# Seven instead of three strips of a graph attention layer with their two units side by side

### What is the reference?

```python
h = jnp.maximum(_layernorm(x, axis=-1), 0.0)
Wh = jnp.einsum('bnf,hfd->bhnd', h, W)
ei = jnp.einsum('bhnd,hd->bhn', Wh, a1)
ej = jnp.einsum('bhnd,hd->bhn', Wh, a2)
e = ei[:, :, :, None] + ej[:, :, None, :]
e = jnp.where(e > 0, e, ALPHA * e)
e = jnp.where(adj[None, None] > 0, e, MASK_VAL)
att = jax.nn.softmax(e, axis=-1)
h = jnp.einsum('bhij,bhjd->bhid', att, Wh)
x = x + jax.nn.elu(h.transpose(0, 2, 1, 3).reshape(B, N, H * hs))
```

### Which lines change?

`WIDE` goes from 3 to 7: strips 3 to 6 also go piece by piece with both units, and strip 7 alone goes unit by unit. VectorE's reductions of both units of strips 0 to 6 stand at slot 8V + 1, behind the next strip's first piece; before, units 4 and 5 stood at 17 and 19 and unit UN from 6 on at 4 UN + 3, where units 14 and 15 still stand.

```diff
-WIDE = 3
+WIDE = 7
...
-REDUCE_AT = (1, 1, 9, 9, 17, 19)
+REDUCE_AT = tuple(8 * (UN // 2) + 1 for UN in range(2 * 7))
```

### What does the profiler show before the change?

How to read it: one execution, slowest core, us unless ns; L and a number is a source line. 1 busy time by engine, 2 the same in 40 slices (tenths; PEclk the granted TensorE clock), 3 DMA queues, 4 the chain that set the end, 5 groups by cost and what they waited for, 6 DMA issues and landing times. The chain is left out here.

```text
span 551.1 us, 11419 instructions; the slowest of 8 cores (545.2 to 551.1 us)
## 1 busy us (share of the span) xinstructions
PE 523.6 (95%) x4621; PEld 353.6 (64%) x4621; DVE 432.5 (78%) x659; ACT 378.2 (69%) x443; POOL 361.7 (66%) x251
## 2 busy tenths in 40 slices
PE   8989899998999999999999999779999999999993
PEld 7777544333444334433353337669999999999993
DVE  4976977776788877888778835689999889988754
ACT  3563677665757678587765752289999879999811
POOL 0134575778968989789898983077713668857641
PEclk9989999999899999999999999889999999999997
DMA  7985035555444455354522230140011102100022
GB/s 175 329 122 176 2 80 118 149 124 117 117 118 122 124 145 153 82 147 122 131 70 70 51 102 17 39 78 2 2 40 39 29 11 41 24 16 3 1 72 82
DMA packets 44756, 47.43 MB, mean 86 GB/s; under 512 B 12128, under 2 KB 28320, under 8 KB 44704
## 3 DMA queue, kind: packets, MB, share of 16 engines
q1 hardware_dynamic: 40336, 46.44, 32.8%
q10 hardware_dynamic: 4368, 0.27, 0.6%
HBM read 44.04 MB, written 2.39 MB: 84 GB/s over the span
## 5 line engine op out<-in xcount | busy, mean ns | idle before, releaser
L1618 PE MATMUL psA<-xy,ring_p 128*128 128x195 bf16 x1024 | 174.0, 248 | 3.6 <-DVE ring_p L1500 3.1
L1618 PE MATMUL psA<-xy,ring_s 128*128 128x195 bf16 x1024 | 173.9, 248 | 0.0
L1444 ACT ACTIVATE ring_s<-eiB,xr 128x1024 int8<-128x1024 f32 x112 | 118.0, 1133 | 0.0
L1618 PEld LDWEIGHTS psA<-xy,ring_p 128*128 128x128 fp8e4 x1024 | 99.6, 97 | 5.6 <-issue 2.4
L895 DVE SCALAR_TENSOR_TENSOR e_hi<-psS,mask 128x1024 f32<-128x1024 f32 x72 | 87.1, 1217 | 18.9 <-PE psS L1130 18.8
L1618 PEld LDWEIGHTS psA<-xy,ring_s 128*128 128x128 fp8e4 x1024 | 99.7, 97 | 0.0
L778 ACT ACTIVATE e_hi<-e_hi 128x1024 f32<-128x1024 f32 x72 | 74.5, 1054 | 35.0 <-DVE e_hi L895 34.0
L536 POOL TENSOR_TENSOR e_sums<-e_hi 128x1024 f32<-128x1024 f32 x30 | 71.7, 2398 | 13.8 <-ACT e_hi L778 12.5
L778 ACT ACTIVATE e_sb<-e_sb 128x1024 f32<-128x1024 f32 x56 | 57.9, 1053 | 32.6 <-DVE e_sb L895 32.5
L895 DVE SCALAR_TENSOR_TENSOR e_sb<-psS,mask 128x1024 f32<-128x1024 f32 x56 | 67.9, 1218 | 14.2 <-PE psS L1130 14.2
L536 POOL TENSOR_TENSOR e_sums<-e_sb 128x1024 f32<-128x1024 f32 x24 | 57.2, 2387 | 21.7 <-ACT e_sb L778 21.5
(11 more groups left out here) (181 smaller groups left out, 783.1 us busy)
## 6 DMA issues: line engine op xcount, KB each, us to landing
rb_nrm<-reciprocals SPq DMA_DIRECT2D x64, 256.0 KB, 4.1
xr<-adjT SPq DMA_DIRECT2D x24, 512.0 KB, 4.7
eiB<-ei_between SPq DMA_DIRECT2D x7, 512.0 KB, 6.8
wh<-x SPq DMA_DIRECT2D x4, 512.0 KB, 8.7
e_sb<-adjT SPq DMA_DIRECT2D x1, 2048.0 KB, 18.1
rb_nrm<-adjT SPq DMA_DIRECT2D x1, 2048.0 KB, 22.9
xr<-x SPq DMA_DIRECT2D x4, 512.0 KB, 4.7
out<-o_sb SPq DMA_DIRECT2D x4, 512.0 KB, 2.9
```

Source lines behind the costliest of these rows:

```text
L1444: ins = act.activation(ring_s[:, n % RING, k, :], row, ACT.Sign, bias=ejb[:, KC * c + k, hd:hd + 1])
L1618: ins = pe.matmul(psA[:, i % BANKS, br * PARTS * XW:(br + 1) * PARTS * XW], part[:, n % RING, k, tt * TW + j * P:tt * TW + (j + 1) * P], x ...
```

### What were the times without the change?

| | before |
|---|---|
| median of 3 runs | 552.79 us |
| the profiled execution: its own time / its span | 552.95 us / 551.1 us |
| second layer's products (slowest core) | about 370 to 542 us |
| TensorE busy in 505 to 520 us, matmuls | 15.00 of 15.00 us, 180 |
| ScalarE busy in 505 to 520 us | 14.94 us |
| VectorE busy in 505 to 520 us | 13.29 us |
| granted TensorE clock, mean of the cores | 0.982 to 0.991 |

### What was predicted before the run?

The prediction took TensorE to bound the second layer. It summed 4 us of stall at the border into strip 7, 5 of tail, less 1 of waits won back, to +8: 561 us, range 553.5 to 566.

### Did it help?

The edit cost 1.1% of the run time.

The changed kernel takes 558.06 us (median of 4 runs, 556.42 to 558.62) beside 552.46 us of the kernel before (4 runs): ratio 1.011, 95% interval 1.007 to 1.015. It is slower by 5.6 us. Its profiled execution took 557.91 us, its span is 556.1 us.

A forecast was written before the change was run, and what follows sets the result against it.

The forecast's parts named there:

- TensorE is the bound and little is to be won: Second layer, from 380 us: TensorE waits 2.2 us before weight loads, 1.2 before products; those 3.4 us are all winnable.
- the second unit is divided a whole strip later: VectorE's order: the reciprocal of a strip's second unit stands behind the next strip's pair of reductions, delaying that unit's division.
- ScalarE's signs come late through the ELU steps: ScalarE's ELU for the late-divided unit stands between signs that later pieces need; the last signs come about 9 us later.
- The forecast's size, about 4 us: Border of strips 6 and 7: piece 3 ready after 10.9 us, wanted after 8.1; 2.8 us stall, about 4 with ScalarE's delay.
- 5 of tail behind piece 3: Unit 12's reciprocal, ELUs and reductions of units 14 and 15 follow piece 3, no longer hide, cost about 5 us more.
- less 1: Second layer: 1 us of TensorE's waits for masked pieces won back, subtracted in the sum.
- The other side that the forecast named: Wide strips want a piece per 5.4 us, engines run ahead, ELUs find units done: 3.4 us won, 549.4; chance of faster 0.07.

### Why was the prediction right in direction and missed part of the way?

The forecast was 561 us, 8 us more than the time before; measured were 558.06 us beside 552.46.

**The main cause** is the place in VectorE's program of the pairs of reductions, which sum the products of a strip's two units. They stood behind one masked piece of the next strip (1024 rows of one head) and could not end before their own strip's last product, and the second unit's reciprocal of the strip before, an ELU step and the next pieces all stood behind them. With the pairs of units 4 to 13 behind two pieces, and all else as changed, the kernel took 549.81 us (ratio to before 0.9973, interval 0.9954 to 0.9992): the whole loss went, and 1.3 us more beside the kernel before.

**That TensorE is the bound and little is to be won: right, but counted twice.** The forecast named 3.4 us of waits as all that could be won, 2.2 before weight loads and 1.2 before products. They are the same waits: each of the three before a product ends with one before its weight load, as here in the kernel before.

```profile
400.58 0.10 PEld L1618 LDWEIGHTS psA<-xy,ring_p 128*128 128x128 fp8e4 x1 [0.72 <-DVE ring_p L1500]
```

```profile
400.59 0.26 PE L1618 MATMUL psA<-xy,ring_p 128*128 128x195 bf16 x1 [0.49 <-DVE ring_p L1500]
```

With the pairs one piece later, TensorE's last product came 1.3 us sooner, counted from the layer's first reduction, and the last reduction 1.6 us sooner.

**That the second unit is divided a whole strip later: right.** GpSimd's waits for reciprocals grew from 46.8 to 58.8 us. The reciprocal of unit 11, the second of strip 5, ran at 522.8 us, though GpSimd had mixed that unit by 517.9: it stood behind the pair (516.60 to 520.44) and piece 1 (timeline of GpSimd after: the end of the mixing, then the division).

```profile
517.24 0.65 POOL L1375 TENSOR_TENSOR red<-red 128x260 f32<-128x260 f32 x1
523.00 1.24 POOL L1381 TENSOR_TENSOR o_sb<-red,rden 128x256 f32<-128x256 f32 x1 [5.11 <-DVE rden L1535]
```

The Trainium skill says in "PSUM — Partial Sum Buffer", section "Engine vs sequencer instructions", that the queues of ScalarE, VectorE and GpSimd are strict first in, first out; these 4.9 us agree.

**That ScalarE's signs come late through the ELU steps: late, but by another road.** The forecast let piece 3 wait for unit 11's division and ELU, and put the last signs about 9 us later. They came 7.8 us later, counted from the layer's first reduction (526.00 us beside 519.81). But ScalarE reached that ELU step at 524.39 us and found the division done at 524.24. It was late already, by GpSimd: a division that waited 5.05 us for its reciprocal stood in GpSimd's queue right ahead of a subtraction that splits the last head's weighted rows into bf16 parts, and ScalarE's casts waited 2.34 and 3.62 us for GpSimd's part of that split, beside one wait of 1.92 us before (timelines of GpSimd and ScalarE after).

```profile
478.13 1.51 POOL L1381 TENSOR_TENSOR o_sb<-red,rden 128x256 f32<-128x256 f32 x1 [5.05 <-DVE rden L1535]
```

```profile
482.70 1.09 ACT L1486 ACTIVATE xy<-xf 128x1040 bf16<-128x1040 f32 x1 [2.34 <-POOL xf L1361]
...
489.47 1.09 ACT L1486 ACTIVATE xy<-xf 128x1040 bf16<-128x1040 f32 x1 [3.62 <-POOL xf L1361]
```

So piece 0 of strip 7, the last strip, was masked late, and the pair, which here waited for nothing, started 131.2 us behind the layer's first reduction, beside 128.3 with the pairs one piece later. TensorE waited at pieces 1 (1.90 us) and 2 (2.37), hardly at piece 3 (0.25). The forecast's size, about 4 us, is close to the 4.5 measured by luck: it was worked out for another piece and another road. With the last pair alone put behind two pieces, and the earlier pairs left behind one, VectorE waited 1.61 us for piece 1's signs, TensorE then 4.0 us for banks, and the kernel still took 556.80 us.

**The step that failed is the sum: 4 us of TensorE's waits, plus 5 of tail behind piece 3, less 1.** The two aren't in a row. The tail doesn't start at piece 3: unit 12's reciprocal (531.75) waited for GpSimd's mixing, which ended at 531.73, and that queue hung on unit 11's reciprocal at the border. With 72 of the last unit's 128 products left out, TensorE's last product came 6 us sooner, the time was 558.38 us, as with all of them, and from the first to the last reduction it took 161.2 us beside 161.1. On two cores of the changed kernel TensorE's last product came 1.2 us later than on the other six, and the last reduction no later. Waits and tail run side by side, and only the later end counts: behind TensorE's last product on the slowest core the tail added 2.7 us, where the forecast had 5. From the first to the last reduction the change cost 6.5 us, and 5.6 in the medians, beside the 8 forecast.

**The other side that the forecast named, 549.4 us with all 3.4 us won,** is close to what the side-by-side strips took with the pairs well placed (549.81 us), but partly by luck: the gain beside the kernel before was 1.3 us, not 3.4, and that kernel was 1.4 us faster in those runs (551.09 us beside 552.46). The argument, a piece wanted only every 5.4 us and ELU steps that find their units done, fits that order better than this one. With VectorE's reciprocals of four second units and two ELU steps taken ahead of the pair and piece 1 left behind it, the kernel took 554.57 us, between the two: that brought back 4.5 of the 6.5 us between the first and the last reduction.

### What carries over to other kernels?

When an instruction that waits for the end of a stage is moved in an engine's fixed program, list what stands behind it and ask who feeds on each: here a 0.17 us reciprocal behind the pair fed GpSimd, which fed ScalarE, which fed VectorE again. There was a window on both sides: behind one piece the pair held the next pieces (558 us), with the second unit's sums behind four pieces TensorE waited for banks (574 us), and with both behind two pieces neither happened (550 us). And before two delays are added, see whether the chain that ended last passes through both.

### What did the runs show of the hardware?

A wait of TensorE can cost more than its length, through its clock. With `WIDE` alone changed, the granted clock was 0.50 (the lower level, 1.2 GHz) behind a wait of 7.14 us, as these windows of that kernel show (us, then PE, PEld, DVE, ACT and POOL busy with counts, PEclk, DMA share, GB/s):

```profile
461.00:465.00 4.00, 3.71 (x24) 3.47 (x25) 3.96 (x6) 4.00 (x5) 4.00 (x5) 0.50 0.28 37
465.00:470.00 5.00, 5.00 (x49) 4.83 (x47) 4.30 (x4) 5.00 (x6) 3.67 (x5) 0.77 0.00 0
470.00:484.00 14.00, 14.00 (x168) 14.00 (x167) 5.06 (x7) 7.91 (x8) 4.82 (x4) 1.00 0.27 40
```

A full-rate stretch has 12 products per us (168 in 14); the 4 us behind the wait had 24 instead of some 45. The length of a wait alone doesn't tell. In the changed kernel six of the eight cores kept a granted clock of 1.00 around the waits of 1.90 and 2.37 us at the border into strip 7; behind the same waits it was 0.50 on core 5 from 527 to 529 us and on core 7 from 530 to 532.

VectorE's mask operation takes 1.23 us alone and 2.72 beside a GpSimd operation, which itself took 2.79 instead of 1.81 (both after, at the border):

```profile
525.35 2.72 DVE L1500 SCALAR_TENSOR_TENSOR ring_p<-ring_s,mask 128x1024 int32<-128x1024 int32 x1
```

```profile
524.20 2.79 POOL L1410 TENSOR_TENSOR o_sb<-em,x 128x768 f32<-128x768 f32 x1
```

The mask operation ended at 528.07, 1.08 us behind GpSimd's end at 526.99. The Trainium skill, "SBUF — State Buffer", section "SBUF: two separate sides", says that these two engines share a port pair, which a VectorE instruction with two SBUF inputs and a GpSimd instruction that reads SBUF can't hold together: the one holds it for the whole instruction while the other is blocked. An operation that ends 1.08 us behind the other's end, close to its own 1.23, agrees. It masked piece 2, so some 1.5 us of TensorE's wait of 2.37 us for that piece are its stretch, an estimate from 2.72 less 1.23.
